# Sorted mixture of experts: resident blocks, spread routing, moved weight splits and fp32 down products

## The edit

All 23 blocks of sorted rows get a place of their own (ten in `work`, thirteen in `G`, which is free after the last attention projection), and they are loaded one after the other with six semaphores for groups of blocks. Routing of batches 0 to 2 is planned over more heads, its four scatters are separate steps, and four mask instructions become one. The eight splits of the down weights go, and the routed down product is done in plain fp32. The three splits of shared weights and the x differences are subtracted on VectorE; the eleven gate and up splits are planned beside the shared tiles, whose first two products are planned before the last head ends. Destination numbers are ordered so that the results of one partition are contiguous, and two loads fetch them instead of four. The fill of `slots` is issued earlier.

```diff
-NXB = 6
+XB_GROUPS = [1, 2, 4, 5, 5, 6]
+XB_GROUP = [g for g, n in enumerate(XB_GROUPS) for _ in range(n)]
-WCHUNKS = 22
+WCHUNKS = 14
...
-    "m_stat": 10.53, "m_xn": 11.7, "m_T": 11.91, "m_route": 12.73, "m_pick": 13.31, "m_mask": 13.75, "m_rank": 14.5, "m_pos": 15.0,
-    "m_scatter": 15.4, "m_weight": 15.9,
...
-    "s_gu": 0, "s_T": 1.15, "s_down": 1.9,
+    "m_stat": 10.53, "m_xn": 11.7, "m_T": 11.91, "m_route": 12.73, "m_pick": 13.31, "m_mask": 14.3, "m_rank": 15.5, "m_pos": 16.2,
+    "m_weight": 17.3, "m_scatter": 16.8,
+
+    "z_stat": 0.1, "z_xn": 0.3, "z_T": 0.5, "z_route": 0.7, "z_pick": 1.5, "z_mask": 1.6, "z_rank": 1.9, "z_pos": 2.0, "z_blocks": 2.05,
+    "z_weight": 3.6, "z_scatter": 2.6, "x_split3": 1.75,
+
+    "s_gu": -0.3, "s_T": 0.85, "s_down": 1.6,
...
-    for j in range(WCHUNKS):
-        yield END - 10 + 0.4 * j, "w_split", j
+    for j in range(3):
+        yield END - 4.5 + 0.8 * j, "w_split", j
+    for j in range(3, WCHUNKS):
+        yield END + 0.3 + 0.3 * (j - 3), "w_split", j
...
-        yield from at(t, i, "s_gu", "s_T", "s_down")
+        yield (END - 1.45 if i == 0 else END - 0.5 if i == 1 else t + AT["s_gu"]), "s_gu", i
+        yield from at(t, i, "s_T", "s_down")
...
-        DH = [rK[0:F2, 2048 * k:2048 * k + 2048].rearrange("p (e c) -> p e c", e=E) for k in range(2)]
-        DL = [a.rearrange("p (e c) -> p e c", e=E) for a in (elow[0:F2, 5632:7680], slow[0:F2, 0:2048])]
+        DN = [a.rearrange("p (e c) -> p e c", e=E) for a in (eraw[0:F2, 5632:7680], sraw[0:F2, 0:2048])]
...
-        xb = [work[:, 5120 + ROW * i:5120 + ROW * i + ROW] for i in range(NXB)]
+        xrows = [work[:, 5120 + ROW * i:5120 + ROW * i + ROW] for i in range(10)] + [
+            G[:, :, :].rearrange("p h o -> p (h o)")[:, ROW * i:ROW * i + ROW] for i in range(BLOCKS - 10)]
...
-                if k >= NXB:
-                    sp.wait_ge(s["b_xT"], k - NXB + 1)
-                    sp.wait_ge(s[f"stored{(k - NXB) % NYB}"], 16 * ((k - NXB) // NYB + 1))
-                sp.dma_start(xb[k % NXB], d["slots"][bass.ds(row, P), :]).then_inc(s[f"ld_xb{k % NXB}"], 16)
+                if k == 10:
+                    sp.wait_ge(s["x3_done"], B)
+                sp.dma_start(xrows[k], d["slots"][bass.ds(row, P), :]).then_inc(s[f"ld_xb{XB_GROUP[k]}"], 16)
...
-            for b in range(B):
-                sp.dma_start(both[:, 2 * b:2 * b + 2], d["by_slot"][2 * S * b:2 * S * b + 2 * S, :].rearrange("(i p s) c -> p i s c", i=2, s=2)
-                             ).then_inc(s[f"ld_both{b // 2}"], 16)
+            for h in range(2):
+                sp.dma_start(both[:, 4 * h:4 * h + 4], d["by_slot"][0:2 * T, :].rearrange("(p i s) c -> p i s c", i=NT, s=2)[:, 4 * h:4 * h + 4]
+                             ).then_inc(s[f"ld_both{h}"], 16)
...
-                three(pe, ps[:, 6 + k % 2, 0:DM],
-                      [(bhH[k % 2][:, c * P:c * P + P], bhL[k % 2][:, c * P:c * P + P], DH[c][:, bass.ds(e, 1), :], DL[c][:, bass.ds(e, 1), :])
-                       for c in range(2)]).then_inc(s["down_done"], 1)
+                for c in range(2):
+                    last = pe.matmul(ps[:, 6 + k % 2, 0:DM], bh[k % 2][:, c * P:c * P + P], DN[c][:, bass.ds(e, 1), :],
+                                     start=(c == 0), stop=(c == 1))
+                last.then_inc(s["down_done"], 1)
...
-            def b_hH(k):
-                act.wait_ge(s["hidT_done"], NT + k + 1)
-                if k >= 2:
-                    act.wait_ge(s["down_done"], NT + k - 1)
-                act.copy(bhH[k % 2], ps[0:F2, 4 + k % 2, 0:DM]).then_inc(s["hid_hi"], 1)
...
-                for j in range(2):
-                    for slot in range(2):
-                        link(dve.tensor_scalar(mask[:, j, slot, :], iota8[:, :], rt[:, 2 * b + j, 2, slot:slot + 1], None, ALU.is_equal))
+                link(dve.tensor_tensor(mask, iota8[:, :].unsqueeze(1).unsqueeze(1).to_broadcast([P, 2, 2, E]),
+                                       rt[:, z, 2, 0:2].unsqueeze(3).to_broadcast([P, 2, 2, E]), ALU.is_equal))
...
+            def w_split(j):
+                if j >= 3:
+                    return
+                high, raw, low = chunk_of_weights(j)
+                dve.wait_ge(s["wsplit"], j + 1)
+                dve.tensor_tensor(low, raw, high.bitcast(F32), ALU.subtract).then_inc(s["shared_lo"], 1)
...
-                dve.tensor_tensor(bhL[k % 2], ps[0:F2, 4 + k % 2, 0:DM], bhH[k % 2].bitcast(F32), ALU.subtract).then_inc(s["hid_lo"], 1)
+                dve.tensor_copy(bh[k % 2], ps[0:F2, 4 + k % 2, 0:DM]).then_inc(s["hid_lo"], 1)
...
-        "slot_id": c((2 * (np.arange(NT)[None, :, None] * P + np.arange(P)[:, None, None]) + np.arange(2)).astype(np.uint32)),
+        "slot_id": c((2 * (np.arange(NT)[None, :, None] + NT * np.arange(P)[:, None, None]) + np.arange(2)).astype(np.uint32)),
```

More of the change, by code:

```diff
@@ L176, in plan @@
             yield 16 * (b - 1) + AT[name + "1" if b == 1 and name != "a_lnT" else name], name, b
-    routing = ("m_stat", "m_xn", "m_T", "m_route", "m_pick", "m_mask", "m_rank", "m_pos", "m_scatter", "m_weight")
+    routing = ("stat", "xn", "T", "route", "pick", "mask", "rank", "pos", "weight")
     for b in range(B - 1):
-        yield from at(16 * b + 15, b, *routing)
+        for name in routing:
+            yield 16 * b + 15 + AT["m_" + name], "m_" + name, b
+        for j in range(4):
+            yield 16 * b + 15 + AT["m_scatter"] + .9 * j, "m_scatter", 4 * b + j
     for name in routing:
-        yield END + AT[name + "3"], name, B - 1
-    yield END + AT["m_blocks3"], "m_blocks", 0
-    for j in range(WCHUNKS):
-        yield END - 10 + 0.4 * j, "w_split", j
+        yield END + AT["z_" + name], "z_" + name, B - 1
+    for j in range(4):
+        yield END + AT["z_scatter"] + .01 * j, "z_scatter", 4 * (B - 1) + j
+    yield END + AT["z_blocks"], "z_blocks", 0
+    for j in range(3):
+        yield END - 4.5 + 0.8 * j, "w_split", j
+    for j in range(3, WCHUNKS):
+        yield END + 0.3 + 0.3 * (j - 3), "w_split", j
     for b in range(B - 1):
-        yield END - 6.5 + 1.3 * b, "x_split", b
+        yield END - 7.2 + 0.9 * b, "x_split", b
     yield END + AT["x_split3"], "x_split", B - 1
@@ L189, in plan @@
         t = END + 0.72 * i + (0.1 if i >= NT - 2 else 0)
-        yield from at(t, i, "s_gu", "s_T", "s_down")
+        yield (END - 1.45 if i == 0 else END - 0.5 if i == 1 else t + AT["s_gu"]), "s_gu", i
+        yield from at(t, i, "s_T", "s_down")
 AFTER = {
-    "act": {"piece": 0.13, "scores": 0.4, "probs_T": 0.5, "f_up": 0.22, "f_stat": -0.28, "G": 0.69, "a_lnT": 0.35, "m_route": 0.2,
+    "act": {"piece": 0.13, "scores": 0.4, "probs_T": 0.5, "f_up": 0.22, "f_stat": -0.28, "G": 0.69, "a_lnT": 0.35, "m_route": -0.17, "z_route": 0.3,
             "x_split": 0.06, "w_split": 0.25, "s_gu": 0.3, "s_T": 0.1},
     "dve": {"piece": 0.65, "head_max": 0.2, "scores": 0.715, "piece_T": 0.13, "values": 0.39, "project_out": 0.08, "f_xqT": 0.1,
-            "f_hT": 0.16, "f_down": 0.32, "a_lnT": 0, "m_T": 0.23, "m_route": 0.15, "x_split": 0.2,
+            "f_hT": 0.16, "f_down": 0.32, "a_lnT": 0, "m_T": 0.23, "m_route": 0.38, "z_T": 0.23, "z_route": 0.2, "x_split": 0.2,
             "s_gu": 0.45, "s_T": 0.25, "s_down": 0.4},
-    "pool": {"f_norm": 0.02, "piece": 0.19, "scores": 1.24, "f_peak": 0.12, "f_stat": -0.05, "a_stat": 0.14, "m_stat": 0.58, "m_xn": 0.5, "x_split": 0.7, "w_split": 0.5},
+    "pool": {"f_norm": 0.02, "piece": 0.19, "scores": 1.24, "f_peak": 0.12, "f_stat": -0.05, "a_stat": 0.14, "m_stat": 0.58, "m_xn": 0.5, "z_stat": 0.1, "z_xn": 0.2, "w_split": 0.1},
 }
@@ L354, in chunk_of_weights @@
                 high, c0, n, rows = rA[:, 7040:7808], 3456, 768, P
-            elif j < 14:
+            else:
                 high, c0, n, rows = rA[:, 512 * (j - 3):512 * (j - 2)], 512 * (j - 3), 512, P
[L357 to L360, removed]
+            raw, low = (eraw, elow) if j >= 3 else (sraw, slow)
             return high, raw[0:rows, c0:c0 + n], low[0:rows, c0:c0 + n]
@@ L367, in build @@
         shL = [workr[:, 3456 + 768 * i:3840 + 768 * i] for i in range(2)]
-        xb = [work[:, 5120 + ROW * i:5120 + ROW * i + ROW] for i in range(NXB)]
-        xb_id = [work[:, 5120 + ROW * i + DM:5120 + ROW * i + ROW].bitcast(U32) for i in range(NXB)]
+        xrows = [work[:, 5120 + ROW * i:5120 + ROW * i + ROW] for i in range(10)] + [
+            G[:, :, :].rearrange("p h o -> p (h o)")[:, ROW * i:ROW * i + ROW] for i in range(BLOCKS - 10)]
         bxH, bxL = [[stager[:, 512 * i + c:512 * i + c + 256] for i in range(2)] for c in (0, 256)]
-        bhH, bhL = [[stager[0:F2, 1024 + 512 * i + c:1024 + 512 * i + c + 256] for i in range(2)] for c in (0, 256)]
+        bh = [stage[0:F2, 1024 + 512 * i:1024 + 512 * i + 256] for i in range(2)]
         both = stage[:, 2048:6144].rearrange("p (i s c) -> p i s c", i=NT, s=2)
@@ L396, in build @@
```

(69 more changed lines are left out.)

3 lines of the change are left out of this document (removed).

## What the kernel has to compute

```python
x = x + tanh(g_ffn[1]) * moe(layernorm(x))

def moe(x):                       # T = 1024 tokens, E = 8 experts, K = 2, F = 176, width 256
    scores = softmax(x @ gate_weight.T)
    topk_w, topk_idx = top_k(scores, 2);  topk_w /= sum(topk_w)
    cw = zeros(T, E).at[token, topk_idx].add(topk_w)
    g = silu(einsum('th,efh->tef', x, w_gate)) * einsum('th,efh->tef', x, w_up)
    y = einsum('te,teh->th', cw, einsum('tef,ehf->teh', g, w_down))
    return y + (silu(x @ sw_gate.T) * (x @ sw_up.T)) @ sw_down.T      # shared expert, 352 wide
```

## The kernel as it stood

| | |
|---|---|
| median of 3 executions | 716.1 us (716.03 to 718.59) |
| the profiled execution, its own time | 715.64 us |
| span of its trace | 713.8 us |
| mean granted TensorE clock | 0.925 |
| TensorE busy | 581.4 us (81%) |
| VectorE busy | 492.1 us (69%) |
| GpSimd busy | 442.8 us (62%) |
| ScalarE busy | 373.4 us (52%) |
| loads of `slots` into `work` | 23, 128.5 KB each, 2.1 us to landing |
| loads of `by_slot` into `stage` | 4, 512 KB each, 5.7 us to landing |

### Profiler output for the unedited kernel

One profiled execution on the slowest core, in us unless ns is written; L12 is line 12 of the kernel. 1 busy time (PEld: TensorE's weight loads), 2 busy tenths in 40 slices (PEclk: granted clock), 3 DMA queues, 4 the chain that ended last, 5 costly groups with the idle time before them and its releaser, 6 DMA issues.

```text
span 713.8 us, 9939 instructions
## 1 busy us (share of the span) xinstructions
PE 581.4 (81%) x2792; PEld 440.9 (62%) x2792; DVE 492.1 (69%) x1107; ACT 373.4 (52%) x837; POOL 442.8 (62%) x430
## 2 busy tenths in 40 slices
PE   4789689666966989999889998999987777889870
PEld 3444345323534777777677777788776657777760
DVE  4697978979985687868869689666774416534334
ACT  2888785582633835476344773444434733234430
POOL 1097778694757776677587776877757982113340
PEclk9989889986997999999999999999989979979985
DMA  9500011000059000000000000500004000212225
GB/s 319 221 2 0 0 60 59 0 0 1 0 206 331 18 0 1 1 1 1 1 31 1 0 1 20 214 1 1 1 1 133 1 0 8 68 38 90 89 74 185
DMA packets 13725, 38.96 MB, mean 55 GB/s; under 512 B 2752, under 2 KB 9280, under 8 KB 12072
## 3 DMA queue, kind: packets, MB, share of 16 engines
q1 hardware_dynamic: 11800, 33.21, 13.8%
q0 software_dynamic: 1872, 5.12, 2.0%
HBM read 32.15 MB, written 15.51 MB: 67 GB/s over the span
## 4 chain that ended last, share of the span: by engine, by line
PE 24%; DVE 17%; issue 14%; POOL 10%; DMA 3%; ACT 2%; SPq 0%; POOLq 0%; DVEq 0%; ACTq 0%
PE ps L474 6%; PE ps L717 5%; PE ps L692 4%; PE ps L728 4%; DVE hs L1462 3%; POOL by_slot L1787 3%; POOL elow L1782 2%; DVE rr L1434 2%; POOL slots L1769 1%; PE ps L704 1%; DMA sraw<-in_dn 1%; PE ps L680 1%; DVE stage L1456 1%; DVE x L1650 1%; ACT work L1057 1%
## 5 line engine op out<-in xcount | busy, mean ns | idle before, releaser
L1057 ACT ACTIVATE work<-ps,hs,rq 128x256 f32<-128x256 f32 x128 | 71.1, 559 | 110.7 <-DVE hs L1467 110.6
L1687 POOL TENSOR_TENSOR work<-work,bcz 128x512 f32<-128x512 f32 x64 | 81.8, 1290 | 19.5 <-DVE work L1293 19.4
L547 PE MATMUL ps<-work,nwin 128*128 128x512 f32 x128 | 74.8, 668 | 12.5 <-DVE stage L1299 7.1
L1732 POOL TENSOR_TENSOR work<-work 128x512 f32<-128x512 f32 x60 | 62.3, 1039 | 30.1 <-ACT work L1050 29.6
L728 PE MATMUL ps<-G,work 128*128 128x256 f32 x256 | 70.5, 400 | 12.2 <-DVE work L1478 12.2
L1462 DVE TENSOR_REDUCE hs<-ps 128x2 f32<-128x512 f32 x64 | 44.0, 687 | 44.6 <-PE ps L692 44.6
L717 PE MATMUL ps<-work,ctxn 128*128 128x256 f32 x256 | 71.8, 406 | 0.0
L1752 POOL TENSOR_TENSOR work<-work,hs 128x512 f32<-128x512 f32 x64 | 66.7, 1042 | 7.9 <-DVE hs L1472 7.9
L1050 ACT COPY work<-ps 128x512 f32<-128x512 f32 x64 | 37.7, 589 | 60.6 <-PE ps L474 60.5
L692 PE MATMUL ps<-stage 128*128 128x256 f32 x256 | 66.7, 383 | 0.4 <-DVE work L1293 0.4
L474 PE MATMUL ps<-rA,xT 128*128 128x512 f32 x192 | 58.9, 445 | 5.0 <-ACT work L1050 2.2
(11 more groups left out here) (280 smaller groups left out, 1486.4 us busy)
## 6 DMA issues: line engine op xcount, KB each, us to landing
slots<-in_fill SPq DMA_DIRECT2D x8, 1028.0 KB, 15.5
work<-slots SPq DMA_DIRECT2D x23, 128.5 KB, 2.1
eraw<-in_gu SPq DMA_DIRECT2D x1, 2816.0 KB
stage<-in_w SPq DMA_DIRECT2D x2, 1024.0 KB, 9.2
G<-in_Wo SPq DMA_DIRECT2D x1, 2048.0 KB, 12.2
stage<-by_slot SPq DMA_DIRECT2D x4, 512.0 KB, 5.7
sraw<-in_sh SPq DMA_DIRECT2D x1, 1088.0 KB
x<-in_x SPq DMA_DIRECT2D x1, 1024.0 KB, 7.5
```

Of the source, the lines that this page charges most:

```text
L547: pe.matmul(ps[:, Y_BANK, :], nwin[:, P - CH - CH * jj:2 * P - CH - CH * jj], hC[n % HC], start=(jj == 0), stop=(jj == JT - 1)).then_inc(s ...
L1057: act.activation(Pb[n % 4][:, qt, :], ps[:, n % 2, qt * S:qt * S + S], ACT.Exp, bias=hs[:, n % 4, 2 + qt:3 + qt], scale=rq[:, (n // GRP) % ...
L1687: pool.tensor_tensor(hC[n % HC], hb[n % HB], Cs[hf], ALU.mult).then_inc(s["hc_done"], 1)
L1732: pool.tensor_tensor(psq[p % 2], praw[p % 4], praw[p % 4], ALU.mult).then_inc(s["psq_done"], 1)
```

## Timing with the edit

Run time went down by 2.6%.

The changed kernel takes 698.04 us (695.79 to 700.92, 4 runs), beside 716.64 us for the kernel before on the same chip: a ratio of 0.9738, with a 95% interval of 0.9697 to 0.9780, or 18.6 us less. The profiled execution has a span of 699.1 us at a mean granted clock of 0.924.

What follows compares the result with a forecast made beforehand. The prediction held that three stretches at the end set the time: last heads, shared tiles with the routed start, and routed loop. 5 + 4 + 12 - 3 + 1 = 19 us of 716.1 gave 697 us, range 689 to 707.

Steps and rivals of the forecast that it cites:

- The heads: Last heads, 560 to 587 us: normalisations wait behind weight splits on GpSimd; moving or dropping these gains 5 us.
- the shorter mask chain: Shared tiles and start of the routed blocks: together with two products done earlier, it gains 4 us.
- The planned times of routing: Routing of batches 0 to 2, spread over more heads: counted as zero.
- From the last head to the first store: Shared tiles and routed blocks' start, 614 to 634.5 us: 4 us gain; eleven GpSimd splits, about 14 us, fit beside TensorE.
- the two shared products done early: Two shared tiles' products fill holes in the last heads; having them done earlier contributes to 4 us gained in the shared tiles.
- The routed loop: Resident blocks bring all stores from 2.7 to 2.1 us each: 12 us gained, less 3 for fp32 down.
- The price of the fp32 down product: Routed loop: two fp32 products take 0.86 us against about 0.72 for six fp32r; 0.14 us a block, 3 us lost.
- The strongest way to the other side: Stores' ring of three paces the loop, fp32 adds 3 us, splits delay the first block: about 722 us; slower 0.05.
- Its second half: Before the first routed block: splits hold that block back by more than the heads gain.
- The end of the kernel: Last load: longer result runs shorten it by perhaps 1 us.
- The early fill: Fill of `slots` issued earlier: counted as zero.

## Review

### Why the forecast of 697 us held while most of its terms did not

The total was forecast to 1 us, by terms of the wrong size that cancelled, and so in part by luck. By the traces the stretches gave 16.6 us in the heads, 12.1 in the routed loop and 0.1 at the end, and took 11.5 between the last head and the first store: 17.3 in all, beside 18.6 between the medians. The gain has three main causes. All 23 blocks are resident: with six buffers put back alone the kernel took 708.99 us in place of 698.04, and the loop 60.8 in place of 47.7. The splits, and the x differences with them, are out of GpSimd's way in the heads: some 10 us, by two traces that take the same time up to head 54. And one mask instruction stands in place of four: 704.81 us with four, 697.56 with one, both with the old routing times.

**The heads: 5 us forecast, 16.6 gained.** The forecast put the loss down to GpSimd's splits ahead of the normalisations at 560 to 587 us. Heads 18 to 63 went from 243.7 to 227.1 us, in two parts:
- *The splits, some 10 us.* The changed kernel with its routing and its four mask instructions as before takes 200.8 us for heads 18 to 54, like the kernel before, and then 32.8 in place of 42.9. Of the 10.1 us between them, 6.4 lie in heads 55 to 63, where TensorE of the kernel before waited 8.0 us, from 555 us on, for normalisations that GpSimd ran among the splits. So the forecast's mechanism is borne out by the trace, with 6.4 us for its 5. It missed the other 3.7, at head 54 to 55: there ScalarE waited 6.8 us for the load of shared weights, whose cast was planned ten heads ahead of the end, and TensorE 2.5 us. GpSimd's first splits waited 3.6 us for casts then, so that part of the 6.4 may come by the same wait; no run separates them. With the three shared splits alone put back ten heads ahead the changed kernel took 708.48 us and its heads 6.9 us more, but that is not the loss of the kernel before: VectorE, which does their subtractions now, was held for 6.8 us by the cast, TensorE for 6.5, and the clock then fell to 0.51.
- *Four mask instructions, 6.6 us.* The forecast counted the routing in the heads as zero and the shorter mask chain as a help in the shared tiles. With four instructions VectorE's next sums meet GpSimd's work, are recorded with about 1 us in place of 0.17, and hold back a head's evacuation; TensorE idles for 2.77 us and loses its clock (0.66 over ten us). With four of them, and the old times, heads 18 to 54 took the 200.8 us of the kernel before again. By the Trainium skill (SBUF — State Buffer, Who interferes with whom), a VectorE instruction with two inputs in SBUF contends with a GpSimd instruction that reads SBUF, and one of them blocks fully; the trace agrees, 0.17 us going to 1.06.

The planned times of routing, with their spread scatters, were rightly counted as zero beside a single mask instruction: with the old ones the same heads took 227.1 us. Beside four they were not tried.

**From the last head to the first store: 4 us gain forecast, 11.5 lost.** This is the step that failed. It said that the eleven splits left on GpSimd "fit beside TensorE's work there". They fit in time, some 14 us of 48.4, but not beside VectorE: the mask chain of the last batch, four instructions of 0.17 to 0.19 us, took 1.2 us each; the scatter waited 2.5 us behind a split; and TensorE, whose order has the ranks of routing between the shared tiles, waited and worked at a clock of 0.80 in place of 0.97. Moving only the subtractions behind the scatter (and five small instructions ahead of it) brought the last head to the first store from 60.1 to 53.8 us, and the kernel to 692.66 us. The 5 us that are still above the 48.6 of the kernel before are not explained by a run. The traces point at the two shared products done early, which the forecast counted as a gain: VectorE's step on the second of them now stands ahead of the last normalisation, TensorE waits 3.4 us for that in place of 1.7, and then works ten us at a clock of 0.67 in place of 0.98 and above.

**The routed loop: 9 us net forecast (12 less 3), 12.1 gained.** The mechanism was right. First store to last fell from 59.8 to 47.7 us, and went to 60.8 with six buffers. (The forecast's 58.5 us before ends at the last store but one.) The price of the fp32 down product was forecast at 0.14 us a block: stores are 2.26 us apart, against 2.11 for blocks that were present before, so 0.15 us, of which the products themselves are 0.07 (0.87 us in place of 0.80; the forecast's 0.72 for the latter comes to 0.70 by its own spacing). With six buffers the whole loop took only 1.0 us more in fp32, not 3; the resident blocks gained 13.1, not 12.

**The strongest way to the other side,** in which the ring of three stores paces the loop, did not come about. Its second half did in part: the splits took back 6.3 us of the heads' gain, through the chain of routing and not by being late themselves.

**The end of the kernel: 1 us forecast, 0.1 gained.** Fewer and longer runs in the last loads did not shorten the 19.3 us. **The early fill** shows no cost that can be told from the spread of the runs; it was not put back by itself.

### What to carry to other kernels

A long wait is not priced by its own length. ScalarE's 6.8 us cost the kernel before 3.7 us at most at its head; a wait of 6.5 us in the same place cost 8.6 at that head once VectorE's list had a step behind it. So follow a wait through the engines that come after it. For the same reason, putting one part back into a changed kernel shows its price there and not what it cost the old one; compare the two traces as well. Moving work off GpSimd's crowded stretch is not free where it lands: VectorE instructions of 0.17 us with two inputs in SBUF took 1 us beside it, so keep it away from latency chains, here simply behind the scatter. A forecast whose total is right may be wrong in most terms.

### What was not expected of the hardware

- An instruction of 128x8 on VectorE is recorded with 0.17 us alone and with up to 1.18 us beside GpSimd's 512-wide ones. One of 128x2, in the changed kernel, waited through three of them in a row:

```profile
605.09 3.78 POOL L1777 TENSOR_TENSOR elow<-eraw,rA 128x512 fp32r<-128x512 f32 x3
605.32 3.58 DVE L1549 TENSOR_TENSOR xp<-xp 128x2 f32<-128x2 f32 x1
```

- A short idle of TensorE can cost more than itself: 2.77 us without work were followed by ten at a clock of 0.66, and 6.5 us by ten at 0.51. But 2.52 us, in the kernel before ahead of 549.94 us, were followed by ten at 0.97.
- Two fp32 products of 88x128 by 256 columns took 0.87 us in the loop (641.84 to 642.71), six fp32r ones 0.80 (676.47 to 677.27 in the kernel before): hardly a difference at full clock.
